# One tile fewer at the end of a grouped expert stage, row numbers copied with the bias, and each store waiting for its own combine

### Which function is being tuned?

```python
x = x + relu(concat([ln(x), adj @ ln(x)], -1) @ gnn_weight + gnn_bias)      # adj: 8192 x 8192
xf = ln(x)
H = gelu(xf @ W1 + b1)                                                      # 128 -> 512, exact gelu
probs = softmax(H @ Wg + bg); assign = argmax(probs)                        # 8 experts
for e in range(8):
    y = H @ Wd[e] + bd[e]                                                   # 512 -> 128
    out = out + where(assign == e, probs[:, e] * y, 0)
return x + out
```

### What does the change do?

It leaves out the second tile of the last pair (its bias, its four expert matmuls, its combine and its store): whatever the rows' experts, (8192 - 8) // 128 + 8 = 71 tiles hold all rows. The copy of the row numbers moves from behind the combine to ahead of the bias of the same pair, and the wait for the ring's old stores moves with it. Each tile's combine counts up a semaphore of its own, `o_first` for the first tile and `o_done` for the second, and each store waits for that of its tile; `out_done` is gone, and what waited for it waits for `o_done`. GpSimd's last round of the ring is written out behind the loop.

```diff
@@ -49,6 +49,8 @@
 DUMMY = E * REGION
 MAXT = N // P + E
 PAIRS = MAXT // 2
+MOST = (N - E) // P + E
+assert MOST == MAXT - 1
 EPS = 1e-5
 RING = 6
 assert PAIRS % RING == 0
...
@@ -209,7 +211,8 @@
         rows_in = [sem(f"rows_in{s}") for s in range(RING)]
         n2_done, t2_done, xh2_done, xl2_done = sem("n2_done"), sem("t2_done"), sem("xh2_done"), sem("xl2_done")
         h2_done, gelu2_done = sem("h2_done"), sem("gelu2_done")
-        y_done, base_done, out_done = sem("y_done"), sem("base_done"), sem("out_done")
+        y_done, base_done = sem("y_done"), sem("base_done")
+        o_first = [sem(f"o_first{s}") for s in range(RING)]
         o_done = [sem(f"o_done{s}") for s in range(RING)]
         stored = [sem(f"stored{s}") for s in range(RING)]
 
...
@@ -220,6 +223,10 @@
         def h2_bank(k, h):
 
             return H2B[(2 * k + h // 2) % 3]
+
+        def before_last(r, k):
+
+            return o_done[(k - 2) % RING], r + (k - 2) // RING + 1
 
         def t2_bank(i):
 
...
@@ -780,29 +787,29 @@
                     skip_runtime_bounds_check_because="the table holds min(e, E - 1) * D, e a sum of comparisons")
                 return es
 
-            def with_bias(i, k, es):
+            def with_bias(i, r, k, es, reused, tiles=2):
 
                 if not (isinstance(i, int) and i < 2):
-                    dve.wait_ge(out_done, i - 1)
-                for t in range(2):
+                    dve.wait_ge(*before_last(r, k))
+                if reused is not None:
+                    dve.wait_ge(stored[k], reused)
+                nc.vector.tensor_copy(ids[:, k, :], rows2[:, k, :, D + 3].bitcast(U32))
+                for t in range(tiles):
                     last = nc.vector.scalar_tensor_tensor(out=half2[:, k % 2, t, :], in0=bdb[:, bass.ds(es[t], D)],
                                                           scalar=rows2[:, k, t, D + 2:D + 3],
                                                           in1=rows2[:, k, t, 0:D], op0=ALU.mult, op1=ALU.add)
                 last.then_inc(base_done, 1)
 
-            def combine(i, k, reused):
+            def combine(i, k, tiles=2):
 
                 s = k % 2
                 dve.wait_ge(y_done, i + 1)
                 dve.wait_ge(base_done, i + 1)
-                if reused is not None:
-                    dve.wait_ge(stored[k], reused)
-                for t in range(2):
-                    last = nc.vector.scalar_tensor_tensor(out=o2[:, k, t, :], in0=ps[:, YB[s], t * D:(t + 1) * D],
-                                                          scalar=rows2[:, k, t, D + 2:D + 3],
-                                                          in1=half2[:, s, t, :], op0=ALU.mult, op1=ALU.add)
-                last.then_inc(out_done, 1)
-                nc.vector.tensor_copy(ids[:, k, :], rows2[:, k, :, D + 3].bitcast(U32)).then_inc(o_done[k], 1)
+                for t in range(tiles):
+                    nc.vector.scalar_tensor_tensor(out=o2[:, k, t, :], in0=ps[:, YB[s], t * D:(t + 1) * D],
+                                                   scalar=rows2[:, k, t, D + 2:D + 3],
+                                                   in1=half2[:, s, t, :], op0=ALU.mult, op1=ALU.add
+                                                   ).then_inc((o_first, o_done)[t][k], 1)
 
 
             for c in range(NC):
...
@@ -869,20 +876,16 @@
             def steps2(i, r, k, es, reused=None, p=None, last=False):
 
                 if p is None or p >= 1:
-                    combine(i - 1, (k - 1) % RING, reused)
+                    combine(i - 1, (k - 1) % RING)
                 if not last or k + 2 < RING:
                     ln_lo2(i + 2, k % 2)
                 if p is not None:
                     chain_first(p)
                 if not last or k + 3 < RING:
                     normalise2(i + 3, (k + 3) % RING, (r + (k + 3) // RING + 1) * 32)
-                with_bias(i, k, es[2 * k:2 * k + 2])
+                with_bias(i, r, k, es[2 * k:2 * k + 2], reused, 1 if last and k == RING - 1 else 2)
                 if p is not None:
                     chain_last(p)
-
-            def o_count(r, k):
-
-                return (r if k >= 1 else r - 1) * 32
 
             dve.wait_ge(bd_in, 16)
             dve.wait_ge(early_done, 1)
...
@@ -890,17 +893,17 @@
                 es = experts_of(r * RING, RING)
                 for k in range(RING):
                     p = r * RING + k
-                    steps2(p, r, k, es, o_count(r, k) if p > RING else None, p=p)
+                    steps2(p, r, k, es, r * 32 if r else None, p=p)
             dve.wait_ge(tab_done, 1)
             with dve.Fori(ASSURED, ROUNDS - 1) as r:
                 es = experts_of(r * RING, RING)
                 for k in range(RING):
-                    steps2(r * RING + k, r, k, es, o_count(r, k))
+                    steps2(r * RING + k, r, k, es, r * 32)
             r = ROUNDS - 1
             es = experts_of(r * RING, RING)
             for k in range(RING):
-                steps2(r * RING + k, r, k, es, o_count(r, k), last=True)
-            combine(PAIRS - 1, RING - 1, o_count(ROUNDS, 0))
+                steps2(r * RING + k, r, k, es, r * 32, last=True)
+            combine(PAIRS - 1, RING - 1, 1)
 
 
         @block.gpsimd
...
@@ -953,12 +956,12 @@
                     rstd(ln_index(r + 1))
                     exps(r)
                     scatter(r, s)
-            def store(r, k):
-
-
-                pool.wait_ge(cst_in, 16)
-                pool.wait_ge(o_done[k], r)
-                for t in range(2):
+            def store(r, k, tiles=2):
+
+
+                for t in range(tiles):
+                    pool.wait_ge(cst_in, 16)
+                    pool.wait_ge((o_first, o_done)[t][k], r)
                     nc.gpsimd.indirect_dma_start(
                         out=out, out_offset=bass.IndirectOffsetOnAxis(
                             ap=ids[:, k, t:t + 1], axis=0),
...
@@ -977,11 +980,13 @@
                     exps(NB - 1)
                 if p == 8:
                     scatter(NB - 1, 1)
-            with pool.Fori(3, ROUNDS + 1) as r:
+            with pool.Fori(3, ROUNDS) as r:
                 for k in range(RING):
                     store(r, k)
             for k in range(RING):
-                pool.wait_ge(stored[k], 32 * ROUNDS)
+                store(ROUNDS, k, 1 if k == RING - 1 else 2)
+            for k in range(RING):
+                pool.wait_ge(stored[k], 32 * ROUNDS - (16 if k == RING - 1 else 0))
 
 
         @block.tensor
...
@@ -1134,12 +1139,13 @@
                                          w1h[:, hs], w1l[:, hs], xh2[:, s, :], xl2[:, s, :], start=True, stop=True)
                 last.then_inc(h2_done, 1)
 
-            def expert(i, s, es):
-
+            def expert(i, r, k, es, tiles=2):
+
+                s = k % 2
                 pe.wait_ge(gelu2_done, i * KH + KH // 2)
                 if not (isinstance(i, int) and i < 2):
-                    pe.wait_ge(out_done, i - 1)
-                for t in range(2):
+                    pe.wait_ge(*before_last(r, k))
+                for t in range(tiles):
                     y = ps[:, YB[s], t * D:(t + 1) * D]
                     for k in range(KH):
                         if t == 0 and k == KH // 2:
...
@@ -1191,12 +1197,13 @@
                 if p == 9:
                     count(NB - 1, LASTG)
 
-            def round2(i, p=None, last=False):
-
+            def round2(r, p=None, last=False):
+
+                i = r * RING
                 es = experts_of(i, RING)
                 for k in range(RING):
                     s = k % 2
-                    expert(i + k, s, es[2 * k:2 * k + 2])
+                    expert(i + k, r, k, es[2 * k:2 * k + 2], 1 if last and k == RING - 1 else 2)
                     if not last or k + 2 < RING:
                         hidden2(i + (k + 2), (k + 2) % RING)
                     if not last or k + 3 < RING:
...
@@ -1208,11 +1215,11 @@
             pe.wait_ge(early_done, 1)
             pe.wait_ge(run_done, NB - 2)
             for r in range(ASSURED):
-                round2(r * RING, p=r * RING)
+                round2(r, p=r * RING)
             pe.wait_ge(tab_done, 1)
             with pe.Fori(ASSURED, ROUNDS - 1) as r:
-                round2(r * RING)
-            round2(PAIRS - RING, last=True)
+                round2(r)
+            round2(ROUNDS - 1, last=True)
 
 
 def _constants():
```

### What does the profiler show before the change?

How to read it: one execution, slowest core, us unless ns; L and a number is a source line. 1 busy time by engine, 2 the same in 40 slices (tenths; PEclk the granted TensorE clock), 3 DMA queues, 4 the chain that set the end, 5 groups by cost and what they waited for, 6 DMA issues and landing times. The chain is left out here.

```text
span 980.0 us, 16319 instructions
## 1 busy us (share of the span) xinstructions
PE 955.8 (98%) x4984; PEld 794.3 (81%) x4985; DVE 809.0 (83%) x1358; ACT 729.0 (74%) x967; POOL 411.5 (42%) x446
## 2 busy tenths in 40 slices
PE   5999999999999999999999999999999999999995
PEld 4888887878787878787878787878787877999995
DVE  5988988888888888888888888888888898668663
ACT  5998787777777777777777777777777877554552
POOL 6550305252525252524242424343434335567754
PEclk9999999999999999999999999999999999999998
DMA  8876999999999999898989999999999987123320
GB/s 287 305 245 242 367 364 334 349 354 354 345 363 341 364 339 365 339 363 344 357 345 349 360 352 353 345 357 357 379 408 350 372 341 255 32 73 105 87 76 21
DMA packets 59402, 294.91 MB, mean 301 GB/s; under 512 B 8778, under 2 KB 19533, under 8 KB 26593
## 3 DMA queue, kind: packets, MB, share of 16 engines
q1 hardware_dynamic: 54864, 285.80, 78.4%
q0 software_dynamic: 4352, 8.53, 2.4%
q10 hardware_dynamic: 144, 0.07, 0.0%
HBM read 285.24 MB, written 9.65 MB: 301 GB/s over the span
## 5 line engine op out<-in xcount | busy, mean ns | idle before, releaser
L515 DVE TENSOR_TENSOR lo<-raw,hi 128x1024 fp32r<-128x1024 f32 x512 | 613.4, 1223 | 70.5 <-ACT hi L355 49.4
L355 ACT CAST hi<-raw 128x1024 fp32r<-128x1024 f32 x512 | 533.5, 1053 | 148.2 <-PE ps L993 137.8
L991 PE MATMUL ps<-hi,zh 128*128 128x512 f32 x1024 | 408.7, 399 | 1.4 <-DVE lo L515 1.3
L993 PE MATMUL ps<-hi,zl 128*128 128x512 f32 x1024 | 399.7, 390 | 0.0
L992 PE MATMUL ps<-lo,zh 128*128 128x512 f32 x1024 | 399.0, 390 | 0.0
L991 PEld LDWEIGHTS ps<-hi,zh 128*128 128x128 f32 x1024 | 192.5, 188 | 53.6 <-DVE lo L515 12.8
L993 PEld LDWEIGHTS ps<-hi,zl 128*128 128x128 f32 x1024 | 192.2, 188 | 41.3
L992 PEld LDWEIGHTS ps<-lo,zh 128*128 128x128 f32 x1024 | 192.6, 188 | 38.2
L912 POOL TENSOR_TENSOR ms<-st 128x4 f32<-128x4 f32 x32 | 22.7, 709 | 335.4 <-DVE st L522 313.4
L937 POOL DMA_INDIRECT buckets<-rows,slot x64 | 68.8, 1074 | 165.6 <-DVE slot L666 150.3
L928 POOL TENSOR_TENSOR ex<-cst,df 128x32 f32<-128x32 f32 x16 | 99.7, 6232 | 11.6 <-DVE df L633 11.6
(11 more groups left out here) (105 smaller groups left out, 743.1 us busy)
## 6 DMA issues: line engine op xcount, KB each, us to landing
raw<-in_adj SPq DMA_DIRECT2D x256, 1024.0 KB, 5.7
xg<-in_x SPq DMA_DIRECT2D x32, 256.0 KB, 4.8
u<-buckets SPq DMA_DIRECT2D x72, 66.0 KB
u<-in_wd SPq DMA_DIRECT2D x4, 512.0 KB, 8.0
out<-o,ids POOLq DMA_INDIRECT x72, 2.3
buckets<-rows,slot POOLq DMA_INDIRECT x64, 5.4
buckets<-padrows SPq DMA_DIRECT2D x9, 66.0 KB
u<-in_bd SPq DMA_DIRECT2D x1, 512.0 KB, 8.9
```

The lines of the kernel that those rows point to most:

```text
L355: act.copy(hi[:, j % HL, :], raw[:, c % RAW, h, :]).then_inc(hi_done, 1)
L515: nc.vector.tensor_tensor(lo[:, j % HL, :], raw[:, c % RAW, h, :], hi[:, j % HL, :].bitcast(F32), ALU.subtract).then_inc(lo_done, 1)
L991: nc.tensor.matmul(dst, ah, bh, start=start, stop=False)
L993: return nc.tensor.matmul(dst, al, bh, start=False, stop=stop)
```

### How long did it take before?

| | |
|---|---|
| median of 3 runs | 981.41 us (980.62 to 981.89) |
| profiled execution | 981.82 us, its span 980.0 us |
| PE busy | 955.8 us (98%) |
| VectorE (DVE) busy | 809.0 us (83%) |
| ScalarE (ACT) busy | 729.0 us (74%) |
| GpSimd (POOL) busy | 411.5 us (42%) |
| L1147 expert matmul, x576 | 70.5 us |
| L962 store of a tile, x72 | 71.7 us, 996 ns each |

### What was expected?

TensorE was taken to bound the second phase, GpSimd's queued stores the end. Minus 1.28, minus 0.35 and 0.1 back made about minus 1.5 us, with up to 0.16 more; forecast 979.7 us (before less 1.7), range 978.7 to 980.9.

### Faster or slower?

The edit hardly moved the run time (-0.2%).

Over 13 runs each the kernel before takes 981.09 us and the changed one 979.01 us (978.59 to 979.68): 2.08 us less, ratio 0.998 with a 95% interval of 0.9973 to 0.9987, which is 1.3 to 2.6 us.

What follows compares the result with a forecast made beforehand.

Steps and rivals of the forecast that it cites:

- What bounds the end: At the kernel's end, GpSimd's four stores are queued behind each other, 1.28 us apart, not waiting for the last pair's combine.
- One store is one turn, minus 1.28 us: At the end, the fourth of GpSimd's stores falls away, which takes off 1.28 us.
- Four matmuls fewer, 0.45 us and covered: On TensorE at the end, four matmuls fewer (0.45 us) are covered by the queued stores and add no gain.
- The first store released earlier, minus 0.35 us: At the end, the first store is released by the first combine, not the row-number copy: 0.35 us earlier, queue shifting along.
- The extra waits in GpSimd's queue, 0.1 us back: In GpSimd's queue, the extra waits were estimated to give back 0.1 us of the gain.
- Up to 0.16 us between the phases: Between the phases, the copy no longer stands before VectorE's low half of the next input: up to 0.16 us more gain.
- The ring's old stores as the slower side: Waiting for old stores before the bias could stall VectorE and TensorE: about 983.5 us; chance of slower 0.07.

Runs made afterwards that it cites:

- the waits alone: The changed kernel with all 72 tiles, so only the copy moved and each store waiting for its own combine: 980.12 us against 980.51 before, ratio 0.9995.

### Why was the prediction right, and which terms were off?

- **What bounds the end.** It was said that GpSimd's queue of indirect stores, not the last pair's matmuls and combine, sets the end. That is the main cause of the outcome, 1.63 of the 2.08 us: with one store fewer after the last pair but one, and the first of them released earlier, the last store starts 3.76 us after that pair's first combine instead of 5.39. Putting the store back alone gave 5.06; putting the four matmuls back alone gave 3.77; leaving the tile out alone, with the waits as they were, gave 4.10. The chain of waits before the change runs from TensorE's last matmuls over the last pair's combine and copy into the second of the four stores, and so seems to say the opposite; but with the tile left out alone that copy was done 1.06 us earlier, and the store started 2.82 us after the first combine of the last pair but one, as before. Four stores more than in the changed kernel made the time 984.32 us against 981.17 for the kernel before (ratio 1.0035, 1.0021 to 1.0049).
- **One store is one turn, minus 1.28 us.** A turn is the time from one store's start to the next one's, 0.98 us busy and 0.30 between. Right to 0.02: 1.29 from leaving out the tile, 1.30 from putting back the store. As a page of the Trainium skill, "DMA: Bandwidth & Descriptors", section "Latency and other measured facts", has it, a DMA from GpSimd needs about 1 us until its first byte, which it puts down to the emission by the Q7, GpSimd's own cores; no run here shows when a store's first byte moves, and the 0.98 us for which the profile has GpSimd busy with a store is of that size.
- **Four matmuls fewer, 0.45 us and covered.** Covered they were, but the size was half of what it is: the 32 in the row that it was worked out from are instructions, and the trace has eight of them for a tile's four matmuls. With the four put back, TensorE's last stretch took 3.73 us instead of 2.84, so 0.89, and the last combine came 0.75 later. As both end ahead of the queue's turn, the sum did not feel it; had TensorE set the end, the forecast of that gain would have been short by 0.44 us.
- **The first store released earlier, minus 0.35 us.** Right: 0.34 with the waits alone. Making the first store wait for both combines again gave 0.27 of it back, so most of it is the store's own wait and 0.08 the moved copy.
- **The extra waits in GpSimd's queue, 0.1 us back.** This is the term of the sum that was off: an estimate worked out from no row, and no run shows such a cost. The turn stayed at 1.28 us with the gap of 0.30, which fits a queue that gets through its waits ahead of the stores themselves: at 968.95 us the chain of waits after the change has it at the wait behind the last store, while the last store but one begins at 969.22. So the end gave 1.63 us and not 1.5.
- **Up to 0.16 us between the phases.** Not settled. TensorE's idle time there fell from 1.02 to 0.82 us in a window of 10, but from the first combine of the second phase to that of the last pair but one the kernel took 126.34 us against 126.38. Six kernels with the moved copy took 126.08 to 126.34 and two without it 126.27 and 126.38: a gain of 0.1 to 0.2 is possible and lies inside the spread.
- **The ring's old stores as the slower side.** The wait for them comes earlier, and a kernel of about 983.5 us was named, without a working, if it were to stall. No such wait shows on VectorE: the bias named as the closest place, now at 900.98 us, lies in a window, 894 to 904, in which TensorE is busy for all 10.00 us, and the second phase is not longer.
- **The time.** 979.7 us was named, from 978.7 to 980.9, with the likeliest outcome a change within 0.2%. Measured were 979.01 us and a ratio of 0.998, at that bound. The gain of 2.08 us (1.3 to 2.6 by the interval) is 0.45 more than the 1.63 that the end gave in the trace. The rest is not shown to belong to the change. The interval holds the 1.63, the kernel with the four matmuls put back, whose end is as early in the trace, measured a ratio of 0.9989 (0.998 to 0.9998), and profiles of kernels that are alike up to the second phase reach its first combine anywhere from 839.83 to 841.03 us.

### What carries over to other kernels?

Look at which engine still has a queue after the last result is there: in the kernel before, three stores on GpSimd, 1.28 us each, are still to start when the last combine is done, so a store taken out is worth its whole turn and four matmuls nothing. What a chain of waits names as an instruction's releaser is only what came last ahead of it; move it, as the run without the tile did, and see whether the instruction moves along. Count a row's instructions against the code, too, before working out the price of one call. Work for rows that cannot exist is worth most to remove where it stands last in such a queue, and the queue's first item should be released by no more than it needs. When one such turn is near the noise of the measured time, multiply it and read single turns from the distance between two marks of the same profile.

### What did the runs show of the hardware?

A store whose rows are all unused, and which so writes no row of the output, takes the same turn as one that writes: 0.98 us busy and 0.30 between, in all four that were added behind the changed kernel's last store. They moved no rows: the bytes of GpSimd's DMA queue stay at 8.53 MB, while its packets rise from 4320 to 4448. What the profile shows as a store's time on GpSimd here does not depend on the data moved. A page of the Trainium skill, "Perfetto Trace Analysis", section "Summary: the profiler window per engine type", says that for such a DMA the profile's window reaches up to the end of making its descriptors and hides the movement of data; the turn of the four stores without data agrees.

The time from a semaphore's release to the start of the store that waits for it is 0.84 us after the change: the first combine ends at 966.74 + 0.36 = 967.10 and the store begins at 967.94, with GpSimd idle for the 0.95 us before it. With a queue that is never empty this delay is hidden, and the next store begins after 0.30 us.
